# Last stage of an attention kernel as one line of 28 chunks, with blocks of single image rows

**Profile.** One profiled execution on the slowest core, in us unless ns is written; L12 is line 12 of the kernel. 1 busy time (PEld: TensorE's weight loads), 2 busy tenths in 40 slices (PEclk: granted clock), 3 DMA queues, 4 the chain that ended last, 5 costly groups with the idle time before them and its releaser, 6 DMA issues. The chain is left out here.

```text
span 3113.1 us, 76862 instructions
## 1 busy us (share of the span) xinstructions
PE 3004.5 (97%) x31964; PEld 1430.4 (46%) x31964; DVE 2845.5 (91%) x2083; ACT 2732.7 (88%) x3451; POOL 402.9 (13%) x586
## 2 busy tenths in 40 slices
PE   7998999999999999999999999999999999968998
PEld 6887333333333333333333333333333333347777
DVE  6664999999999999999999999999999999976665
ACT  5555999999999999999999999999999999944443
POOL 2122011111111111111111111111111111101111
PEclk8999999999999999999999999999999999989999
DMA  8878333233333334222432243324332233233332
GB/s 300 305 297 309 122 58 58 64 101 55 59 84 82 55 58 111 59 55 52 122 60 49 55 115 60 58 48 115 58 58 54 52 55 58 52 122 101 124 112 65
DMA packets 143283, 301.82 MB, mean 97 GB/s; under 512 B 18612, under 2 KB 115312, under 8 KB 141936
## 3 DMA queue, kind: packets, MB, share of 16 engines
q1 hardware_dynamic: 118320, 207.68, 19.5%
q0 software_dynamic: 24640, 89.53, 17.7%
HBM read 117.64 MB, written 103.81 MB: 71 GB/s over the span
## 5 line engine op out<-in xcount | busy, mean ns | idle before, releaser
L957 ACT ACTIVATE b_prob<-b_scores 128x448 f32<-128x448 f32 (+1 forms) x2800 | 2379.3, 919 | 17.9 <-PE b_scores L780 15.1
L790 PE MATMUL b_out<-b_prob,b_v_st 128*32 128x448 f32 x11200 | 1341.8, 551 | 0.8 <-ACT b_att L845 0.6
L780 PE MATMUL b_scores<-b_q_st,b_k_st 32*128 32x448 f32 x16800 | 1236.0, 395 | 13.9 <-DMA b_k_st<-k_scratch 10.5
L780 PEld LDWEIGHTS b_scores<-b_q_st,b_k_st 32*128 32x128 f32 x16800 | 695.0, 183 | 1055.6 <-ACT b_prob L957 928.2
L839 DVE TENSOR_TENSOR b_other<-b_other,b_prob 128x1792 f32<-128x1792 f32 x560 | 1131.8, 2021 | 5.9
L839 DVE TENSOR_TENSOR b_total<-b_total,b_prob 128x1792 f32<-128x1792 f32 x560 | 1128.5, 2015 | 0.0
L790 PEld LDWEIGHTS b_out<-b_prob,b_v_st 128*32 128x32 f32 x11200 | 227.7, 108 | 436.2 <-issue 426.2
L1076 POOL DMA_DIRECT2D b_total<-b_prob x55 | 46.6, 848 | 1220.2 <-ACT b_prob L957 1157.0
L576 DVE SCALAR_TENSOR_TENSOR a_parts<-a_bank,a_parts 128x448 fp32r<-128x448 f32 x112 | 69.8, 623 | 63.4 <-ACT a_parts L473 63.4
L835 DVE TENSOR_TENSOR b_total<-b_prob 128x1792 f32<-128x1792 f32 x56 | 113.4, 2024 | 14.0 <-ACT b_prob L957 14.0
L1100 POOL DMA_DIRECT2D b_inv<-inv_scratch x220 | 109.4, 503 | 117.9 <-DMA inv_scratch<-b_inv_few 110.5
(11 more groups left out here) (140 smaller groups left out, 2173.0 us busy)
## 6 DMA issues: line engine op xcount, KB each, us to landing
b_total<-b_other POOLq DMA_DIRECT2D x55, 896.0 KB, 7.0
q_scratch<-a_parts SPq DMA_DIRECT2D x56, 448.0 KB, 7.2
k_scratch<-a_parts SPq DMA_DIRECT2D x56, 448.0 KB, 6.9
b_q_st<-q_scratch SPq DMA_DIRECT2D x56, 448.0 KB, 3.5
b_total<-b_prob POOLq DMA_DIRECT2D x55, 448.0 KB, 6.6
a_x_in<-in_x SPq DMA_DIRECT2D x28, 448.0 KB, 7.3
xT_scratch<-a_xT SPq DMA_DIRECT2D x4, 3136.0 KB, 10.3
att_scratch<-b_att SPq DMA_DIRECT2D x56, 224.0 KB, 1.9
```

The lines of the kernel that those rows point to most:

```text
L780: last = nc.tensor.matmul(scores[:, bank_of(side, h), 0:CW], k_st[g][ks][rows, cols], q_st[rows, slot, qs, :], start=n == 0, stop=n == len ...
L790: last = nc.tensor.matmul(out_ps[h * HD:(h + 1) * HD, 0:CW], v_st[g][:, kt, h * HD:(h + 1) * HD], prob[:, ring, h, :], start=kt == 0, stop ...
L957: nc.scalar.activation(prob[0:m, n % RING, to, :], scores[0:m, of, 0:CW], ACT.Exp, bias=-SHIFT) \
```

**Timings so far.**

| what | value |
| --- | --- |
| median of three runs | 3117.7 us |
| the profiled execution's own time | 3114.79 us |
| its span in the profile | 3113.1 us |
| TensorE busy | 3004.5 us (97%) |
| VectorE busy | 2845.5 us (91%) |
| ScalarE busy | 2732.7 us (88%) |
| GpSimd busy | 402.9 us (13%) |
| mean granted TensorE clock | 0.984 |
| first matmul of part C | at 2772.58 us |

**Task.**

```python
x = x + _L0_conv_ref(_gn(x), L0_conv_w_qkv, L0_conv_w_proj)       # full attention, then a projection
x = x + _L1_conv_ref(_gn(x), L1_conv_Wf, ..., L1_conv_bh)

def _L1_conv_ref(x, Wf, bf, Wg, bg, Wh, bh):
    f = jnp.einsum('bhwc,ck->bhwk', x, Wf) + bf                   # k: 32
    g = jnp.einsum('bhwc,ck->bhwk', x, Wg) + bg
    h = jnp.einsum('bhwc,co->bhwo', x, Wh) + bh
    scores = jnp.einsum('bhik,bhjk->bhij', f, g)                  # 56 x 56 for each image row
    attn = jax.nn.sigmoid(scores)
    return jnp.einsum('bhij,bhjo->bhio', attn, h)
```

**Modification.** Part C becomes one line of N = 28 chunks without loops: step s projects chunk s and runs f and g of chunk s - 9, the scores of s - 10 and the weighted sums of s - 11. Two sets of group norm statistics alternate. y is kept in a ring of 12 chunks, normalization goes chunk by chunk, image rows are padded from 56 to 64 positions, and even and odd rows are kept apart. Each image row has its own block of scores and of weights (64 x 64), so `row_mask` isn't used. In place of transpose, copy and addition, y is multiplied by the identity straight into the PSUM bank in which the weighted sums are then accumulated; ScalarE copies the bank to z. The low part of the attention output is taken by GpSimd in place of VectorE, and each chunk is stored by four transfers in place of one.

```diff
+    N = NC * B
+    BEHIND = NC + 2
+    ROW, ROWS, QUADS = 64, 8, 2
-                def transposes(b, c):
...
-                            for ch in range(CH):
-                                n = c * CW + i * TW
-                                last = nc.tensor.transpose(bank_o[e][0:TW, t * C + ch * P:t * C + (ch + 1) * P],
-                                                           yT[:, ch, n:n + TW], k["ident"][:])
+                def residual(n):
                     for e in range(2):
+                        pe.wait_ge(z_done, START + max(0, 2 * n + e - 1))
+                        for q in range(QUADS):
                             for ch in range(CH):
+                                at_cols = slice(q * C + ch * P, q * C + (ch + 1) * P)
+                                last = nc.tensor.matmul(bank_o[e][:, at_cols], pair(y[:, n % YR, ch, e], q),
+                                                        k["ident"][:], start=q == 0 and ch == 0, stop=False)
...
-                    for t in range(TPC):
-                        ts = slice(t * TW, (t + 1) * TW)
-                        last = nc.tensor.matmul(bank_s[0:TW, ts], fg[:, c % 2, 1, ts], fg[:, c % 2, 0, ts],
-                                                start=True, stop=True)
+                    for q in range(QUADS):
+                        for kk in range(2):
+                            for r in range(2):
+                                row = (4 * q + 2 * kk + r) * SIDE
+                                into = slice((2 * q + kk) * SIDE, (2 * q + kk + 1) * SIDE)
+                                last = nc.tensor.matmul(bank_s[r * ROW:(r + 1) * ROW, into],
+                                                        fg[:, n % 2, 1, row:row + ROW], fg[:, n % 2, 0, row:row + SIDE],
+                                                        start=True, stop=True)
...
-                        for t in range(2):
-                            last = nc.tensor.matmul(bank_o[e][0:TW, t * C:(t + 1) * C],
-                                                    weights[:, c % 2, 2 * e + t, :], h_sb[:, c % 2, 2 * e + t, :],
-                                                    start=True, stop=True)
+                    for q in range(QUADS):
+                        for r, kk in ((0, 0), (1, 1), (0, 1), (1, 0)):
+                            rows = slice(r * ROW, r * ROW + SIDE)
+                            of = slice((2 * q + kk) * SIDE, (2 * q + kk + 1) * SIDE)
+                            last = nc.tensor.matmul(bank_o[r][kk * ROW:kk * ROW + SIDE, q * C:(q + 1) * C],
+                                                    weights[rows, n % 2, of], h_sb[rows, n % 2, q, kk * C:(kk + 1) * C],
+                                                    start=False, stop=q == QUADS - 1)
...
+                for s in range(N + BEHIND + 2):
+                    n = s - BEHIND
+                    b = after_last(s, 2)
+                    if b is not None:
+                        pe.wait_ge(sig_done, START + max(0, n - 1))
+                        gn[b % 2].average_spread(pe, b // 2)
...
+                    if 0 <= n < N:
+                        f_g(n)
...
+                    if 0 <= n - 1 < N:
+                        scores(n - 1)
+                    if 0 <= n - 2 < N:
+                        weighted_h(n - 2)
...
+                    if s < N:
+                        project(s)
+                    if 0 <= n < N:
+                        h_rows(n)
+                    if 0 <= n - 1 < N:
+                        residual(n - 1)
```

More of the change, by code:

```diff
@@ L1168, in part_c @@
         bias_fg = sb("bias_fg", [2 * CK, 1])
-        bias_h = sb("bias_h", [TW, 2, C])
+        bias_h = sb("bias_h", [P, 2, C])
         wp_loaded, w_loaded = sem("wp_loaded"), sem("w_loaded")
-        x_loaded = [sem(f"x_loaded{c}") for c in range(NC)]
-        att_loaded = [sem(f"att_loaded{c}") for c in range(NC)]
+        att_loaded = [sem(f"att_loaded{i}") for i in range(AR)]
+        x_loaded = [sem(f"x_loaded{i}") for i in range(XR)]
+        z_stored = [sem(f"z_stored{i}") for i in range(2)]
@@ L1181, in part_c @@
[L1181 to L1195, removed]
+        y_added, pads, padded = sem("y_added", "PE"), sem("pads", "POOL"), sem("padded", "POOL")
@@ new lines, in part_c, with sb_of, sem_of @@
+        fg_done, fg_read, s_done = sem("fg_done", "PE"), sem("fg_read", "ACT"), sem("s_done", "PE")
+        sig_done = sem("sig_done", "ACT")
+        h_done, h_read = sem("h_done", "PE"), sem("h_read", "DVE")
+        o_done, z_done = sem("o_done", "PE"), sem("z_done", "ACT")
+        gn = []
+        for i in range(2):
+            def sb_of(name, shape, dt=F32, i=i):
+                return sb(f"{name}{i}", shape, dt)
+            def sem_of(name, by, i=i):
+                return sem(f"{name}{i}", by)
+            gn.append(GroupNorm(nc, sb_of, sem_of, k, bank_s[:, CW:CW + 2 * CH]))
@@ new lines, in part_c, with cols, even_odd, pair @@
+        out_rows = out.rearrange("b (n q k e) w c -> b n k w e q c", k=2, e=2, q=QUADS)
+        def cols(c):
+            return slice(c * CW, (c + 1) * CW)
+        def even_odd(t):
+            return t.rearrange("p (j e t) -> p e j t", e=2, t=SIDE)
+        def pair(t, i):
+            return t.rearrange("p r t -> p (r t)")[:, i * 2 * ROW:(i + 1) * 2 * ROW]
+        def prior(n, slots):
+            return max(0, n - slots + 1)
+        def after_last(n, step):
+            b, c = divmod(n - step, NC)
+            return b if c == NC - 1 and 0 <= b < B else None
@@ L1201, in _, with load_att, load_x @@
                     sp.sem_inc(s, START)
[L1203 to L1220, removed]
+                def load_att(n):
+                    b, c = divmod(n, NC)
+                    sp.wait_ge(att_split, START + prior(n, AR))
+                    sp.dma_start(att[:, n % AR], d["att"][b, :, :, cols(c)].rearrange("g p t -> p g t")) \
+                        .then_inc(att_loaded[n % AR], 16)
+                def load_x(n):
+                    b, c = divmod(n, NC)
+                    sp.wait_ge(normed, START + CH * prior(n, YR))
+                    sp.wait_ge(y_done, START + CH * prior(n, XR))
+                    sp.dma_start(xT[:, n % XR], d["xT"][b, :, :, cols(c)].rearrange("h p t -> p h t")) \
+                        .then_inc(x_loaded[n % XR], 16)
                 def load_rest():
@@ L1228, in load_rest, with store @@
                     for e in range(2):
-                        sp.dma_start(bias_h[:, e, :], bh.rearrange("(a n) -> a n", a=1).broadcast_to([TW, C])) \
+                        sp.dma_start(bias_h[:, e, :], bh.rearrange("(a n) -> a n", a=1).broadcast_to([P, C])) \
                             .then_inc(w_loaded, 16)
[L1232 to L1240, removed]
-                sp.dma_start(w_all[:, :, 0:C], w_proj.rearrange("(h p) n -> p h n", p=P)).then_inc(wp_loaded, 16)
[L1243 to L1246, removed]
-                        load_rest()
[L1248 to L1253, removed]
+                def store(n):
+                    b, c = divmod(n, NC)
+                    sp.wait_ge(z_done, START + 2 * (n + 1))
+                    for e in range(2):
+                        for kk in range(2):
+                            sp.dma_start(out_rows[b, c, kk, :, e], z[kk * ROW:kk * ROW + SIDE, n % 2, e]) \
+                                .then_inc(z_stored[n % 2], 16)
+                sp.dma_start(w_all[:, :, 0:C], w_proj.rearrange("(h p) n -> p h n", p=P)).then_inc(wp_loaded, 16)
+                for n in range(3):
+                    load_att(n)
+                    load_x(n)
+                for s in range(N + BEHIND + 2):
+                    if s + 3 < N:
+                        load_att(s + 3)
+                        load_x(s + 3)
+                    if s == 3:
+                        load_rest()
+                    if s > BEHIND + 1:
+                        store(s - BEHIND - 2)
+                for i in range(2):
+                    sp.wait_ge(z_stored[i], START + 64 * (N // 2))
             @block.tensor
@@ L1293, in f_g_h_scores, with h_rows @@
                                             ch == 0, ch == CH - 1)
                     last.then_inc(fg_done, 1)
[L1295 to L1298, removed]
+                def h_rows(n):
+                    for q in range(QUADS):
+                        pe.wait_ge(h_read, START + max(0, 2 * n + q - 1))
+                        for kk in range(2):
@@ L1312, in weighted_h @@
[L1312 to L1321, removed]
-                            last = nc.tensor.matmul(bank_o[e][0:TW, t * C:(t + 1) * C],
-                                                    weights[:, c % 2, 2 * e + t, :], h_sb[:, c % 2, 2 * e + t, :],
-                                                    start=True, stop=True)
-                        last.then_inc(o_done, 1)
@@ L1327, in averages @@
-                def averages(b):
-                    pe.wait_ge(y_done, START + NP2 * (b + 1))
-                    gn.average_means(pe, b)
```

(197 more changed lines are left out.)

164 lines of the change are left out of this document (40 added, 124 removed).

**Outcome.** Run time went down by 0.55%.

The changed kernel took 3099.92 us (median of five runs, 3097.96 to 3102.87), against 3117.7 us of the kernel before on the same chip: a ratio of 0.9945, 95% interval 0.9931 to 0.996. The profiled execution has a span of 3099.1 us; before it was 3113.1 us.

A forecast was written before the change was run, and what follows sets the result against it. TensorE was taken to set the pace in the last stage. Removed boundaries and short waits (-32 us) and added chunk work (+31 us), with the fill about unchanged, summed to -1 us: 3117 us, range 3098 to 3146.

The forecast's parts named there:

- no change: Whole kernel: the terms sum to -1 us, so 3117 us; chance of the same time 0.24.
- taking the boundaries between images out of TensorE's way: Last stage, where one image ends and the next begins: 28 us lost in three stretches, most of it removed by one line.
- short waits in the last image: Last image of the last stage: some 4 us of waits go, counted within the -32 us of the line of chunks.
- 1.1 us a chunk: TensorE in the last stage: more work in each chunk, +31 us over 28 chunks.
- The residual: Each chunk on TensorE: eight transposes become sixteen passes of the same 128 columns, about +0.85 us a chunk.
- the scores: Each chunk on TensorE: as many columns streamed as before, in twice the instructions, about 0.
- the weighted sums: Each chunk on TensorE: 8 passes of 1.98 us become 16 on 64x64 blocks that run side by side, +0.1 us.
- The wider rows: Each chunk on TensorE: wider rows of h and fg cost +0.15 us.
- about what the first image costs now: Start of the last stage: filling the line of chunks costs about the same as the first image did before.
- The feared case, blocks that don't overlap: 64x64 blocks of the weighted sums don't overlap: another 1.7 us a chunk, 28 times, about 3164 us.
- cheap score and residual passes, about 3100 us: Chunks of the last stage: strongest way to a faster end, score and residual passes prove cheap, about 3100 us.

**Why the prediction was right in its range and wrong in its parts.**

The time of 3099.92 us lies at the low edge of the range of 3098 to 3146 us, and it fell clear of the noise (a ratio of 0.9931 to 0.996), the direction given the most weight, faster at 0.40. But the likeliest time was "no change", 3117 us, and that sum was off by 17 us: the added work in the chunks was put 33 us too high, the fill 14 us too low, and the gain at the end of images about 4 us too high. With the first of these errors alone the time would have left the range; that the other two pulled against it is luck.

**Main cause of the measured outcome.** TensorE no longer stands still where one image ends and the next begins. In the kernel before, three such boundaries cost 32.9 us (21 chunks from 2810.61 to 3058.08 us, less 21 x 10.22 us); in the changed kernel the three steps that close an image's statistics cost 1.6 us each, so about 28 us were gained. With the line kept and only the statistics of images 2 to 4 closed at the end of a step again, the kernel took 3128.96 us in place of 3099.92 us: 29 us came back. TensorE then idled for 5.87 us at the first boundary, and for 9.2 us after work resumed its granted clock was 0.50, which cost about 4.6 us more. 1.7 us of that gap belong to this run alone, where VectorE and GpSimd collided, so its 29 us are a size and no exact measure.

**Right: taking the boundaries between images out of TensorE's way.** The prediction counted the matmuls missing in three 50 us stretches, 28 us, and the traces give about 28. It added some 4 us of short waits in the last image, which were not there to be gained: the chunks of that image came 6.91 us apart, and their pieces alone add up to 6.80.

**Wrong: "1.1 us a chunk" of added work for TensorE, +31 us.** This is the term that was mis-sized most: it was -0.08 us a chunk (10.22 to 10.14), about -2 us in all. The residual was sized well: y times the identity takes 1.70 us in place of 0.79, +0.91 where +0.85 was forecast. But the scores fell from 0.96 to 0.60 us, where no change was forecast, and the weighted sums from 1.63 to 1.02, where +0.1 was. (Their 1.98 us before, on which the prediction built, is the length of overlapping records; to the next start it is 1.63.) The wider rows, priced at +0.15, cost f and g 0.11 and h nothing, and the projection fell by 0.10. Small blocks were only counted as making up for their doubled number. The prediction took that they run side by side from 16800 matmuls of 395 ns in 1236.0 us; since records overlap in any case, what points to it is 1236.0 / 16800, 0.074 us each, where a matmul of the same 448 columns on whole blocks in the last stage takes 0.2 us. In fact the four positions of 64x64 blocks work side by side nearly in full: with all weighted sums moved to one position the same 16 passes took 3.59 us in place of 1.02, and the kernel 3170.43 us. The faster blocks pay for the dearer residual. For the scores no such run was made; that they gain in the same way, from two column positions, is argued only.

**Wrong: the filling of the line costs "about what the first image costs now".** No reason was given for it, and it left out that the low part of the attention output moves to GpSimd. From part C's first transfer to the first f and g it took 58.9 us in place of 44.7, +14.2 us. TensorE's first projection waits for that low part, and GpSimd began its first subtraction only at 2780.63 us, 8.4 us after its input was there. With that subtraction back on VectorE the kernel took 3090.99 us and the fill 50.2 us. With only the memsets of the padding moved from GpSimd to VectorE it took 3093.82 us. The remaining 5.5 us of the longer fill were not tested. The matmuls in it aren't more (22.8 us in place of 23.9), but the rows show a second gap that the kernel before doesn't have: the loads of the remaining weights and biases are issued 26.8 us after the first transfer in place of 2.5, ScalarE waits for them ahead of its next high part, and TensorE idles for 7.19 us behind it. With the subtraction on VectorE this gap is still there, 5.29 us. That it makes up the 5.5 us is argued only.

**The feared case, blocks that don't overlap.** It was priced at 1.7 us a chunk over the forecast +0.1, so 1.8 us more than before, 3164 us. In the run with one position the weighted sums took 3.59 us, 1.96 more than the 1.63 before, and the kernel 3170.43 us. So the price was near, and the case didn't come because the blocks do overlap.

**The named way to a faster end, "cheap score and residual passes, about 3100 us".** Its time came, but not its mechanism: the residual wasn't cheap (+0.91 us a chunk), the scores gave 0.36 back, and the weighted sums, which it doesn't name, 0.61.

In all, within part C: about -28 us at the boundaries, -2 us in the chunks and +15 us of waiting and slow clock in the fill (+14.2 with 1.2 us less work in it) make the -15.2 us that the two traces show.

**What to carry to other kernels.**

Where a loop over images ends in a reduction, look at the busy time and the clock of the pacing engine in short stretches at the seam, and take the reduction off its way by working a step ahead; the idle time is not all that a seam costs, since the clock that falls with it comes back late (here 5.9 us idle were followed by 9.2 us at half the clock). Price small matmuls by how many block positions they occupy and not by their number. And when work moves to an idle engine, read what that engine does in the first microseconds of the stage, and look at where the order of the loads moved, because a line that fills late ends late.

**What the runs showed of the hardware that was not expected.**

- The order of the small blocks didn't matter (1.02 us round the four positions, 1.04 us two matmuls of each position in turn), while their positions mattered by 3.5 times (3.59 us at one position).
- Four short memsets on GpSimd, recorded as 2.1 us and done at 2769.02 us, went with a first subtraction 11.60 us later; without them it came 6.3 us sooner after the stage's first transfer.
- In the run with the statistics closed late, VectorE's two normalizations took 2.67 us at 2897.37 us while GpSimd's subtraction ran from 2897.29 to 2899.36, and 0.93 us elsewhere in the same trace. The Trainium skill, "GPSIMD Engine Reference", section "Specifications", says that GpSimd shares its SBUF interfaces with VectorE; the trace agrees in that the two collided here, by 1.74 us. Not every instruction did: in the changed kernel two `bn_stats` took 1.14 us beside such a subtraction (VectorE from 2890.73, GpSimd from 2890.44 to 2892.58 us) and 1.14 us without one.
- Behind 5.87 us without matmuls, in the run with the late statistics, the granted clock was 0.50 (1.2 GHz) for the next 9.2 us of matmuls and 1.00 in the 10 us after them. In the kernel before, behind 4.15 us without matmuls, it was 0.50 for 4.2 us (2893.69 to 2897.90).
